# Blocks of a graph network that end with semaphores only, without GpSimd's drain

## The diff under test

Each of the fifteen blocks is opened with `no_gpsimd_drain=True`. The other engines keep a plain drain at the end of the block; GpSimd has none, and all meet by semaphores. The cleanups are not changed. All fifteen edits are alike:

```diff
 # edge_setup
-        block = ctx.enter_context(nc.Block())
+        block = ctx.enter_context(nc.Block(no_gpsimd_drain=True))
 ...
 # aggregate
         weights_in = sem("weights_in")
-        block = ctx.enter_context(nc.Block())
+        block = ctx.enter_context(nc.Block(no_gpsimd_drain=True))
 
         if clears_tables or loads:
 ...
```

## The computation

```python
x = _layernorm(x + L0(x, src, dst))                       # mean of neighbours, one product
x = _layernorm(x + L1(x, edge_index, edge_type_4))        # sage, sage, attention, relations, fusion
x = _layernorm(x + L2(x, edge_index, edge_attr_2))        # edge products, batch norm, sum by source
x = _layernorm(x + L3(x, edge_index, edge_type_8, edge_weight))  # eight relations
# in each: sums = segment_sum(f(x[src], edge), dst)
```

## Baseline

| | us |
|---|---|
| timed, median of 3 | 9339.45 |
| profiled execution, span | 11291.9 |
| GpSimd busy | 6814.7 (60%) |
| TensorE busy, matmul | 5780.6 (51%) |
| VectorE busy | 4723.1 (42%) |
| ScalarE busy | 1133.8 (10%) |

### One profiled run, no edit

How to read it: one execution, slowest core, us unless ns; L and a number is a source line. 1 busy time by engine, 2 the same in 40 slices (tenths; PEclk the granted TensorE clock), 3 DMA queues, 4 the chain that set the end, 5 groups by cost and what they waited for, 6 DMA issues and landing times. The chain is left out here.

```text
span 11291.9 us, 135050 instructions
## 1 busy us (share of the span) xinstructions
PE 5780.6 (51%) x30105; PEld 4841.3 (43%) x30105; DVE 4723.1 (42%) x16306; ACT 1133.8 (10%) x2570; POOL 6814.7 (60%) x7484
## 2 busy tenths in 40 slices
PE   5555333334555544291777764344355556963333
PEld 4555323334554422161777733333244445833332
DVE  6666333333444401185666623333311213833334
ACT  0000000000000001180000000000122223820000
POOL 5666666665666654507666646666566665836665
PEclk6666555556666666555999975555666667975555
DMA  2111121112333311001666621111356655531111
GB/s 77 45 45 45 24 58 46 46 46 76 90 90 90 88 36 48 1 7 49 186 186 186 185 90 46 46 45 46 70 154 158 159 153 143 159 112 46 46 46 47
DMA packets 666146, 935.82 MB, mean 83 GB/s; under 512 B 276164, under 2 KB 445164, under 8 KB 665500
## 3 DMA queue, kind: packets, MB, share of 16 engines
q0 software_dynamic: 271328, 605.65, 20.2%
q1 hardware_dynamic: 295136, 324.43, 9.4%
q10 hardware_dynamic: 99548, 4.42, 0.7%
HBM read 790.93 MB, written 143.03 MB: 83 GB/s over the span
## 5 line engine op out<-in xcount | busy, mean ns | idle before, releaser
L556 PE MATMUL sage_windows<-sage_hot,sage_message 128*128 128x128 f32 x4992 | 1082.9, 394 | 1345.2 <-DVE sage_hot L388 595.5
L556 PE MATMUL block_windows<-block_hot,block_message 128*128 128x128 f32 x3328 | 943.1, 417 | 1292.2 <-DVE third_acc L476 429.6
L556 PEld LDWEIGHTS sage_windows<-sage_hot,sage_message 128*128 128x128 f32 x4992 | 972.9, 293 | 1455.5 <-issue 805.3
L556 PEld LDWEIGHTS block_windows<-block_hot,block_message 128*128 128x128 f32 x3328 | 762.0, 300 | 1419.7 <-issue 805.4
L1988 POOL DMA_INDIRECT eh_message<-t_q,all_position x880 | 833.2, 947 | 521.4 <-issue 243.4
L374 POOL DMA_INDIRECT block_message<-t_rel,all_src x832 | 790.2, 950 | 573.5 <-issue 210.4
L476 DVE TENSOR_TENSOR first_acc<-first_acc,sage_windows 128x128 f32 (+1 forms) x1664 | 590.9, 355 | 1179.0 <-remote 634.5
L374 POOL DMA_INDIRECT rgcn_message<-t_rel,all_src x832 | 789.6, 949 | 475.8 <-issue 204.0
L374 POOL DMA_INDIRECT gat_message<-t_h,all_src x832 | 790.3, 950 | 461.4 <-remote 202.8
L556 PE MATMUL gat_windows<-gat_hot,gat_message 128*128 128x128 f32 x6656 | 900.8, 292 | 327.9 <-issue 216.5
L374 POOL DMA_INDIRECT sage_message<-t_s,all_src x832 | 789.8, 949 | 460.4 <-issue 196.0
(11 more groups left out here) (429 smaller groups left out, 10362.0 us busy)
## 6 DMA issues: line engine op xcount, KB each, us to landing
eh_window<-t_p SPq DMA_DIRECT2D x880, 64.0 KB
t_hidden<-eh_hidden SPq DMA_DIRECT2D x110, 512.0 KB
sc_rows<-t_hidden SPq DMA_DIRECT2D x110, 512.0 KB, 3.5
eh_low_rows<-t_low SPq DMA_DIRECT2D x110, 256.0 KB
t_rel<-n_h SPq DMA_DIRECT2D x49, 512.0 KB, 2.6
eh_message<-t_q,all_position POOLq DMA_INDIRECT x880
block_message<-in_x,all_src POOLq DMA_INDIRECT x832
sage_message<-t_x,all_src POOLq DMA_INDIRECT x832
```

The costliest lines, as they stand in the source:

```text
L556: last = nc.tensor.matmul(ps[k][:, b, :], message[u][:, f:f + P], hot[:, u, j * P:(j + 1) * P], start=(j == 0), stop=(j == heads - 1))
```

## Timing with the edit

The edit hardly moved the run time (-0.37%).

The changed kernel takes 9303.19 us (median of 5 runs, 9302.19 to 9304.29) against 9339.45: a ratio of 0.9963, with a 95% interval of 0.9953 to 0.9973.

The account below looks back on a forecast made before the run. The last engine to drain at the twenty borders sets the time: 9 us exposed, up to 24 us more at the aggregations, against 17.6 us of cleanups. Net -33 to +9 us, likeliest about -6: 9333 us, range 9307 to 9350.

Parts of the forecast that it names:

- the aggregations: Ends of the six aggregations: with shorter PE and VectorE tails, GpSimd's drain more exposed, up to about 4 us each, 24 us.
- GpSimd's drain is worth what it outlasts the other engines by, not its length: At the twenty block-end borders the last engine to drain sets the time; in the profile this exposes 9 us in all.
- the cleanups' bill: Four cleanups following blocks with indirect transfers: work left undrained waits for them, an estimated 4 x 4.4 = 17.6 us added.
- the list of exposed borders: Borders where GpSimd's drain ends last in the profile: after the softmax 2.5 us, after line 1739 6.5 us; 9 us in all.
- the terms that were put at nothing: Borders of lines 710, 1145 and 1571: no exposed drain counted there in the 9 us total.
- the two borders that were found: After the softmax, 2.5 us exposed against VectorE; after line 1739, 6.5 us against SyncE.

## Review

### Why the prediction was wrong

**The main cause.** GpSimd's drain at the end of a block outlasted every other engine at eleven of the twenty borders, by 42.0 us in all in a second profile of the kernel before that was as long as the timed runs (span 9338.3 us). Leaving it out removed that, and 8.3 us came back in one later stage; with 3.2 us of small differences that is the 36.9 us between this span and that of the changed kernel (9301.4), and 36 in the timed medians. With the drain left out everywhere but in the six aggregations the kernel took 9328.07 us against 9354.15, 26 us less; with it left out in the aggregations alone, 9343.86, 10 us less, the second by an interval that includes no change.

**Right: GpSimd's drain is worth what it outlasts the other engines by, not its length.** This rule of the prediction held. In the second profile of the kernel before, the drain of the block of edge products (edge_hidden) lasted 26.9 us and ended 9.1 us ahead of SyncE; without any drain that stage took 1130.1 us instead of 1129.9. The drain of the block behind the first aggregation (line 710) lasted 8.9 us with GpSimd the last engine, and the stage fell by 8.9.

**Wrong: the cleanups' bill.** The prediction charged an estimated 4 x 4.4 = 17.6 us because the work that a block's drain does would wait for the next cleanup, a meeting of all engines with drains of its own behind a group of blocks. It cost nothing: GpSimd's drains there take 40 to 200 ns after the change. Two of them start 0.2 to 0.3 us behind borders at which GpSimd's drain used to outlast the others by 2.5 and 6.2 us (after the softmax and after line 1739), so a drain of the same kind would still have had over 2 and some 6 us to go. The step that failed took two instructions with the same name, DRAIN, for the same work. The 46 ns at the cleanup before the change could mean "already drained" or "another, plain drain", and the prediction took the first; the second is what the trace after shows. Undrained work does move, but to the next drain of the kind that a block ends with: with the drain left out in the aggregations alone, the drains of the five blocks behind the first five of them grew by 7.4 us in sum (the one of line 865 from 3.1 to 7.4 us). With all of them gone nothing was left to pay.

**Wrong: the list of exposed borders.** From a profile a fifth longer than the timed runs the prediction found 2.5 us after the softmax and 6.5 after line 1739; these were right in the second profile too (2.5 and 6.2). But it counted nothing at line 710, where that profile had GpSimd done at 1400.3 us and SyncE at 1427.5. In an execution of the timed length GpSimd was last there by 84 us, and its drain stood on the path for 8.9 us; so did 6.5 us at line 1571 (the block behind the attention's aggregation) and 1.4 at line 1145 (behind the attention's terms). These 16.8 us are the terms that were put at nothing. Which engine is last at a border was itself a result of the length of that execution.

**Sized too loosely: the aggregations.** The prediction guessed up to 4 us at each of six, 24 us, because the tails behind the last loads would be shorter. They were: VectorE ended 5 us behind the last load of the second aggregation instead of 10. Four of the six gave 4.9, 3.8, 3.2 and 4.4 us, the first and the last 0 and 0.1: 16.4 us. With the 8.7 us of the two borders that were found, the 16.8 that were missed and 0.1 at line 865 these are the 42.0.

**Not foreseen: 8.3 us given back.** The stage that sums by source (line 2103) went from 363.8 to 372.1 us with no edit but at its border. A turn of VectorE's loop there took 6.35 us instead of 6.19, with 0.12 us more between two additions and 0.04 more at the jump to the next turn, places where VectorE waits for no other engine in the profile. It is not the missing drain just ahead: with that one put back the stage took 371.9 us, and the delay moved one addition on. Two or five instructions more in GpSimd's program ahead of the loop left it at 372.1 and 371.2 us. That it hangs on where VectorE's loop lies in its program, which has one semaphore instruction more ahead of it for each changed border, is a guess that fits all the kernels that ran (363.8, 363.0 and 361.5 us with 0, 5 and 11 changed borders ahead, 371.9 with 15, 371.2 to 372.1 with 16) and that no run tested by itself.

### What to carry to other kernels

A drain at a border is worth its end less the end of the next-latest engine; list that difference border by border, and list it from a profile whose span equals the timed runs, because which engine came last changed with the length of the execution here. Where a drain is taken out, look for the next instruction that does the same work rather than the next one with the same name: taken out in part, some of it came back here (the next drains grew by 7.4 us), taken out everywhere, none did. And add up the stages after such a change: 8.3 of 42 us were lost in a loop that nobody edited.

### What the runs showed that was not expected

GpSimd's drain takes time after everything has landed. At lines 710, 865 and 1571 it begins behind a wait for all indirect stores of the block, and lasts 8.879, 3.147 and 6.496 us behind 108, 38 and 79 of them: 82.2, 82.8 and 82.2 ns for each (8879/108, and so on). It is no plain product everywhere: behind 161 stores at line 956 it lasted 4.372 us. The Trainium skill's page "Perfetto Trace Analysis", section "DMA Instruction — SWDGE (GPSIMD)", says that such an instruction's end in the profile is the end of writing descriptors, not of the transfer. The trace agrees: an indirect load lasts 0.94 us on GpSimd, and lands a median of 2.5 us after its issue.

Two executions of one kernel can differ by a fifth under the profiler: 11291.9 and 9338.3 us, at granted TensorE clocks of 0.662 and 0.650, so the clock is not the reason. Nor did the packets of the software_dynamic DMA queue take longer: 20.2% and 24.2% of 16 engines' span, which is 2281 and 2260 us. In the long one VectorE's, TensorE's and SyncE's ends at the borders came later, and most of the drains were hidden; what made it long stays open.
